# A batch's maxima, units and evacuations placed anew over the 16 slots

## The diff under test

Where each slot had 4 maxima items and an interleaving by formula, a plan now lists every slot's steps by hand: S, unit parts, x (the next item of the stream) and PV. The stream is 18 items a group, the 16 maxima with RT behind the fifth and MT at the end, and a slot takes 2 to 8 of them. RT and MT move from the ps_u banks to the three ps_m banks. How many steps a unit's evacuation lags behind its last part is a table (LAG), and so is its bank. The stages of the layer norms, the routing and the selections get other slots, the eight exponentials of the selections are spread between S and M steps, SyncE's list of transfers puts the shift rows first and holds the stack copies of Q and K back in some slots, and the splitting of the weights at the start goes from one place into three slots of the first round, each waiting for its own weight. The diff is cut to this core.

```diff
@@ -53,90 +53,122 @@
...
-UNITS = [
-    [("V3", 0)],
-    [("RT0", 0), ("OUT0", -1)],
-    [("OUT1", -1)],
-    [("MT1", 0), ("OUT2", -1), ("OUT3", -1)],
-    [("Q3", 0)],
-    [("RT1", 0), ("K3", 0), ("ZT0", 1)],
-    [("ZT1", 1), ("ZT2", 1), ("ZT3", 1)],
-    [("MT2", 0), ("Q0", 1)],
-    [("K0", 1), ("EX", 2)],
-    [("RT2", 0), ("Q1", 1)],
-    [("SEL0T", 2), ("CONV", 2)],
-    [("MT3", 0), ("K1", 1), ("XCT", 2)],
-    [("Q2", 1), ("EXT0", 2)],
-    [("RT3", 0), ("K2", 1), ("V0", 1)],
-    [("SEL1T", 2), ("V1", 1)],
-    [("MT0", 1), ("V2", 1), ("EXT1", 2)],
+PLAN = [
+    "x S0 V3 V3 S1 x x V3 V3 x S2 S3 OUT0 x x OUT0 PV",
+    "S0 S1 OUT0 S2 x OUT0 x S3 OUT1 x x PV",
+    "OUT1 OUT1 x x x S0 OUT1 OUT2 S1 OUT2 S2 OUT2 S3 x OUT2 PV",
+    "S0 S1 x x OUT3 S2 S3 OUT3 PV",
+    "x x x OUT3 S0 OUT3 S1 x Q3 x S2 Q3 Q3 S3 x x Q3 x PV",
+    "S0 x S1 K3 x K3 K3 K3 x S2 x S3 ZT0 ZT1 PV",
+    "x S0 ZT2 ZT3 x S1 EX x Q0 Q0 S2 x S3 Q0 Q0 x PV",
+    "S0 S1 x K0 x S2 K0 S3 K0 x x PV",
+    "S0 S1 x K0 x CONV S2 CONV S3 x x x CONV PV",
+    "S0 x x S1 S2 x Q1 x S3 Q1 Q1 Q1 SEL0T x PV",
+    "S0 S1 XCT x S2 K1 K1 S3 x x K1 PV",
+    "S0 x x S1 K1 Q2 S2 x S3 Q2 Q2 Q2 x x PV",
+    "S0 EXT0 x S1 K2 x K2 K2 S2 K2 S3 x x x PV",
+    "S0 S1 V0 V0 x S2 x S3 V0 V0 x SEL1T x PV",
+    "S0 x V1 V1 S1 x V1 S2 S3 x x V1 EXT1 PV",
+    "x x S0 V2 V2 S1 S2 x V2 S3 x V2 PV",
 ]
-ORDER = [u for slot in UNITS for u in slot]
-BANK = {name: k % 2 for k, (name, _) in enumerate(ORDER)}
+OFFSET = {"V3": 0, "Q3": 0, "K3": 0, "EX": 2, "CONV": 2, "SEL0T": 2, "XCT": 2, "EXT0": 2, "SEL1T": 2, "EXT1": 2}
+OFFSET.update({f"OUT{j}": -1 for j in range(4)}, **{f"ZT{j}": 1 for j in range(4)},
+              **{f"{p}{j}": 1 for p in "QKV" for j in range(3)})
+ORDER = list(dict.fromkeys((name, OFFSET[name]) for slot in PLAN for name in slot.split() if name in OFFSET))
+BANK = {"V3": 1, "OUT0": 0, "OUT1": 1, "OUT2": 0, "OUT3": 1, "Q3": 0, "K3": 1, "ZT0": 0, "ZT1": 1,
+        "ZT2": 0, "ZT3": 1, "EX": 0, "Q0": 1, "K0": 0, "CONV": 1, "Q1": 0, "SEL0T": 1, "XCT": 1,
+        "K1": 0, "Q2": 1, "EXT0": 0, "K2": 1, "V0": 0, "SEL1T": 1, "V1": 0, "EXT1": 1, "V2": 0}
+LAG = {"V3": 4, "OUT0": 3, "OUT3": 4, "Q3": 4, "ZT0": 1, "ZT1": 4, "ZT2": 1, "ZT3": 0, "EX": 1, "Q0": 0, "K0": 1, "CONV": 1, "Q1": 0, "XCT": 0, "EXT0": 1, "K2": 1, "V0": 1, "SEL1T": 3, "EXT1": 4, "V2": 1}
 PARTS = {"Q": KT, "K": KT, "V": KT, "O": KT, "C": 3}
-MAX_STEPS = [[(1, s) for s in range(4, 8)], [(1, s) for s in range(8, 12)], [(1, s) for s in range(12, 16)],
-             [(2, s) for s in range(0, 4)]]
+GROUP_STREAM = [("M", s) for s in range(5)] + [("RT", 0)] + [("M", s) for s in range(5, 16)] + [("MT", 0)]
+STREAM_START = 21
 M_BANKS = 3
 DENSE = [(n, r) for n in range(B) for r in ((3,) if n % 2 == 0 else (2, 3))]
 PRODUCTS = 4
 BASES = 16
 GROUP_ROWS = HG * KT
-LN2_SLOT = [2, 4]
-NORM_SLOT = [4, 6, 9, 11]
-SIGN_SLOT = [5, 7, 10, 12]
-ROUTE_SLOT = [7, 9, 11, 14]
-PICK_SLOT = [8, 10, 13, 15]
-RELOAD_SLOT = 13
+RECIP_AT = 3
+LN2_SLOT = [2, 5]
+NORM_SLOT = [3, 6, 9, 11]
+SIGN_SLOT = [6, 9, 11, 12]
+ROUTE_SLOT = [7, 10, 12, 14]
+PICK_SLOT = [9, 11, 13, 15]
+RELOAD_SLOT = 14
+BASE_SLOT = [5, 8, 10, 13]
 IDS_SLOT = 0
-GATHER_SLOT = 3
+GATHER_SLOT = 2
 EMBED_SLOT = 5
-SEL_NORM_SLOT = [10, 13]
-STATS_SLOT = [15, 1]
-LN1_SLOT = 2
-Z_SLOT = [3, 4]
-SEL_EXP_SLOT = [9, 12]
-def interleave(a, b):
-    keyed = [((k + 0.5) / len(x), which, step) for which, x in enumerate((a, b)) for k, step in enumerate(x)]
-    return [step for _, _, step in sorted(keyed, key=lambda e: e[:2])]
+SEL_NORM_SLOT = [8, 11]
+STATS_SLOT = [14, 0]
+LN1_SLOT = 1
+Z_SLOT = [2, 3]
+SEL_EXP_TILES = [{} for _ in range(SLOTS)]
+SEL_EXP_TILES[7] = {2: (0, 0), 4: (0, 1), 5: (0, 2), 6: (0, 3)}
+SEL_EXP_TILES[10] = {2: (1, 0), 3: (1, 1), 4: (1, 2), 5: (1, 3)}
+WEIGHT_SLOT = [8, 11, 13]
 def order_of_slots():
-    slots = []
+    slots, at, parts = [], STREAM_START, {}
     for t in range(SLOTS):
-        parts = [("U", name, off, p) for name, off in UNITS[t] for p in range(PARTS.get(name[0], 1))]
-        maxima = [("M", *m) for m in MAX_STEPS[t % KT]]
-        rest = interleave(maxima[1:], parts)
-        few = 1 if len(rest) < 8 else 2
-        steps = [("S", 0), maxima[0], ("S", 1)] + rest[:2] + [("S", 2)] + rest[2:2 + few] + [("S", 3)] + rest[2 + few:]
-        slots.append((steps, [("PV",)]))
+        steps = []
+        for token in PLAN[t].split():
+            if token[0] == "S" and token[1:].isdigit():
+                steps.append(("S", int(token[1:])))
+            elif token == "x":
+                group, item = divmod(at, len(GROUP_STREAM))
+                steps.append((*GROUP_STREAM[item], group - t // KT))
+                at += 1
+            elif token == "PV":
+                steps.append(("PV",))
+            else:
+                parts[token] = parts.get(token, -1) + 1
+                steps.append(("U", token, OFFSET[token], parts[token]))
+        slots.append(steps)
+    assert at == STREAM_START + G * len(GROUP_STREAM)
+    assert all(parts[name] == PARTS.get(name[0], 1) - 1 for name, _ in ORDER)
     ordered = []
-    for steps, end in slots:
+    for steps in slots:
         outs = {}
         for k, (kind, *unit) in enumerate(steps):
             if kind == "U" and unit[2] == PARTS.get(unit[0][0], 1) - 1:
-                at = min(k + 2, len(steps))
+                at = min(k + LAG.get(unit[0], 2), len(steps) - 1)
                 for ahead in range(k + 1, at):
                     if steps[ahead][0] == "U" and BANK[steps[ahead][1]] == BANK[unit[0]]:
                         at = ahead
                         break
                 outs.setdefault(at, []).append(("E", unit[0], unit[1]))
-        ordered.append([s for k in range(len(steps) + 1) for s in outs.get(k, []) + steps[k:k + 1]] + end)
+        ordered.append([s for k in range(len(steps)) for s in outs.get(k, []) + steps[k:k + 1]])
     return ordered
 SLOT_STEPS = order_of_slots()
+def order_of_transfers():
+    slots, held = [], []
+    for t in range(SLOTS):
+        ends = [s for s in SLOT_STEPS[t] if s[0] in ("E", "MT", "RT")]
+        if t % KT == KT - 2:
+            now = [s for s in ends if s[0] != "E" or s[1][0] not in "QK"]
+            held = [s for s in ends if s[0] == "E" and s[1][0] in "QK"]
+        else:
+            first = [s for s in ends if s[0] == "MT"]
+            now = first + held + [s for s in ends if s[0] != "MT"]
+            held = []
+        slots.append(now)
+    return slots
+SP_UNITS = order_of_transfers()
...
+        def stream_group(b, g, item):
+            return next_group(b, g, item[2] - (item[0] == "RT"))
+        def stream_bank(item):
+            return ps_m[:, GROUP_STREAM.index(item[0:2]) % M_BANKS, :]
+        def wait_stream(pe, b, g, item):
+            n, sg = next_group(b, g, item[2])
+            at = len(GROUP_STREAM) * (G * n + sg) + GROUP_STREAM.index(item[0:2]) - M_BANKS
+            while at >= 0:
+                group, before = divmod(at, len(GROUP_STREAM))
+                kind, s = GROUP_STREAM[before]
+                if kind == "RT":
+                    group -= 1
+                if 0 <= group < G * B:
+                    if kind == "M":
+                        wait(pe, exp_sum_ready, GROUP_ROWS * group + s + 1)
+                    elif kind == "MT":
+                        wait(pe, shift_t_ready, group + 1)
+                    else:
+                        wait(pe, recip_t_ready, group + 1)
+                    return
+                at -= M_BANKS
...
                     g, kt = divmod(t, KT)
-                    if preparing(b, t, 5):
+                    if preparing(b, t, 9):
                         prepare()
+                    if b == 0 and t == 0:
+                        pe.wait_ge(setup_vec, 8)
                     for step in SLOT_STEPS[t]:
-                        mn, mg = next_group(b, g, step[1]) if step[0] == "M" else (B, 0)
-                        if present(mn):
-                            s = step[2]
-                            i, qt = divmod(s, KT)
-                            if s == 0:
-                                pe.wait_ge(q_stack_in, 80 * (G * mn + mg + 1))
-                                pe.wait_ge(k_stack_in, 80 * (G * mn + mg + 1))
-                            at = GROUP_ROWS * mg + s
-                            wait(pe, exp_sum_ready, 64 * mn + (at - M_BANKS + 1 if at >= M_BANKS else 0))
-                            mm(ps_m[:, at % M_BANKS, :], q_stack[0:SCORE_ROWS, mg, i, qt * P:(qt + 1) * P],
-                               k_stack[0:SCORE_ROWS, mg, i, :], start=True, stop=True).then_inc(max_mm, 1)
+                        if step[0] in ("M", "MT", "RT"):
+                            n, sg = stream_group(b, g, step)
+                            if not present(n):
+                                continue
+                            bank = stream_bank(step)
+                            if step[0] == "M":
```

(184 more changed lines are left out.)

7 lines of the change are left out of this document (4 added, 3 removed).

## The program it belongs to

```python
h = tok(x)                                     # (16, 512, 512): embedding, conv, two extensions
z = layernorm(h)
q, k, v = (z @ W.T + b for W, b in ((Wq, bq), (Wk, bk), (Wv, bv)))       # 16 heads of 32
scores = einsum('bhqd,bhkd->bhqk', q, k) / 32 ** 0.5
attn = einsum('bhqk,bhkd->bhqd', softmax(scores, axis=-1), v)
h = h + attn.reshape(B, S, 512) @ Wout.T + bout
return h + ffn(layernorm(h))                   # routing to 64 tiles, spline of 8 values per token
```

## Where the time went without the edit

| what | value |
|---|---|
| time, median of 3 | 2196.95 us |
| profiled execution, its own time | 2211.11 us |
| span of the profile | 2209.3 us |
| PE busy | 1926.1 us (87%) |
| PEld busy | 1142.0 us (52%) |
| DVE busy | 1609.9 us (73%) |
| ACT busy | 1609.6 us (73%) |
| POOL busy | 730.2 us (33%) |
| chain that ended last | PE 55%, DVE 19%, ACT 14%, issue 8%, POOL 3% |
| granted clock, mean | 0.928 |

### Profiler output for the unedited kernel

The page is one execution under the profiler, slowest core; times in us unless marked ns, Lnnn a source line. Parts: engine busy times, 40 slices in busy tenths (PEclk is TensorE's granted clock), DMA queues, the critical chain, the costliest instruction groups (busy, mean ns, idle before and its releaser), DMA issues.

```text
span 2209.3 us, 29383 instructions
## 1 busy us (share of the span) xinstructions
PE 1926.1 (87%) x8044; PEld 1142.0 (52%) x8044; DVE 1609.9 (73%) x3450; ACT 1609.6 (73%) x4084; POOL 730.2 (33%) x1164
## 2 busy tenths in 40 slices
PE   3889989898999889898989989898989999998195
PEld 1555455554555455555555554555555555543183
DVE  4465777877777787777777777778787777866677
ACT  2588777877878787778878787878788777874145
POOL 1010424233242424233242424242332423233447
PEclk7899999999999999999999999999999999999555
DMA  4424242424324242424334252424243342411234
GB/s 134 101 55 129 54 105 60 109 77 104 93 73 121 54 114 66 104 71 106 87 86 108 63 130 57 105 59 112 77 108 87 82 111 53 122 49 39 96 68 88
DMA packets 123700, 194.15 MB, mean 88 GB/s; under 512 B 40208, under 2 KB 44176, under 8 KB 119440
## 3 DMA queue, kind: packets, MB, share of 16 engines
q1 hardware_dynamic: 115728, 187.90, 32.4%
q0 software_dynamic: 7808, 4.36, 1.5%
HBM read 49.89 MB, written 40.53 MB: 41 GB/s over the span
## 4 chain that ended last, share of the span: by engine, by line
PE 55%; DVE 19%; ACT 14%; issue 8%; POOL 3%; DMA 0%; SPq 0%; POOLq 0%; ACTq 0%; DVEq 0%
PE ps_u L580 15%; PE ps_u L633 10%; PE ps_t L665 8%; PE ps_m L657 7%; PE ps_v L678 7%; ACT ps_m L814 5%; DVE minus_max L1097 4%; ACT prob L847 3%; ACT qk_hi L793 2%; POOL out_h L1335 2%; PE ps_u L614 2%; DVE qk_lo L943 2%; PE ps_u L574 2%; ACT sel L756 2%; PE ps_u L618 1%
## 5 line engine op out<-in xcount | busy, mean ns | idle before, releaser
L1097 DVE TENSOR_REDUCE minus_max<-ps_m 128x1 f32<-128x512 f32 x1024 | 689.9, 683 | 323.2 <-PE ps_m L657 320.1
L814 ACT ACTIVATE ps_m<-ps_m,minus_max 128x512 f32<-128x512 f32 x1024 | 677.1, 662 | 141.9 <-DVE minus_max L1097 136.6
L847 ACT ACTIVATE prob<-ps_t 128x512 f32<-128x512 f32 x1024 | 595.3, 595 | 232.0 <-PE ps_t L665 230.7
L657 PE MATMUL ps_m<-k_stack,q_stack 96*128 96x512 f32 x1024 | 480.5, 470 | 47.4 <-issue 38.9
L665 PE MATMUL ps_t<-q_stack,k_stack 98*128 98x512 f32 x1024 | 480.6, 470 | 13.3 <-ACT prob L847 11.4
L665 PEld LDWEIGHTS ps_t<-q_stack,k_stack 98*128 98x128 f32 x1024 | 200.4, 196 | 306.5 <-issue 225.7
L678 PE MATMUL ps_v<-prob,v 128*32 128x512 f32 x2048 | 290.7, 614 | 0.4
L657 PEld LDWEIGHTS ps_m<-k_stack,q_stack 96*128 96x128 f32 x1024 | 200.2, 196 | 142.3 <-issue 84.0
L1304 POOL TENSOR_TENSOR xf<-xf,onehot 128x512 f32<-128x512 f32 x64 | 76.5, 1195 | 559.2 <-DVE tile_idx L1043 559.2
L633 PE MATMUL ps_u<-wo,attn_t 128*128 128x512 f32 x512 | 247.3, 592 | 1.8 <-DVE attn_t L997 1.0
L814 ACT ACTIVATION_READ_ACCUMULATOR ps_m<-ps_m,minus_max 128x1 f32 x1024 | 210.8, 206 | 0.0
(11 more groups left out here) (186 smaller groups left out, 3203.5 us busy)
## 6 DMA issues: line engine op xcount, KB each, us to landing
out_h<-back_h SPq DMA_DIRECT2D x88, 256.0 KB, 3.4
q_stack<-qk_hi SPq DMA_DIRECT2D x256, 64.0 KB, 2.0
q_stack<-qk_lo SPq DMA_DIRECT2D x256, 64.0 KB, 2.0
q_stack<-q_stack SPq DMA_DIRECT2D x64, 256.0 KB, 3.4
k_stack<-qk_hi SPq DMA_DIRECT2D x256, 64.0 KB, 2.0
k_stack<-qk_lo SPq DMA_DIRECT2D x256, 64.0 KB, 2.0
k_stack<-k_stack SPq DMA_DIRECT2D x64, 256.0 KB, 3.4
recip<-recip_rows SPq DMA_DIRECT2D x256, 64.0 KB, 2.4
```

The source lines that it names most:

```text
L657: mm(ps_m[:, at % M_BANKS, :], q_stack[0:SCORE_ROWS, mg, i, qt * P:(qt + 1) * P], k_stack[0:SCORE_ROWS, mg, i, :], start=True, stop=True). ...
L814: a(bank, bank, ACT.Exp, bias=minus_max[:, g % 2, s:s + 1], accum_out=exp_sum[:, g % 2, s:s + 1]).then_inc(exp_sum_ready, 1)
L847: a(prob[:, i, :], ps_t[:, i % 2, :], ACT.Exp).then_inc(prob_ready, 1)
L1097: vec.tensor_reduce(minus_max[:, mg % 2, k:k + 1], ps_m[:, (GROUP_ROWS * mg + k) % M_BANKS, :], X_AXIS, ALU.max, negate=True).then_inc(max ...
```

## A guess before measuring

TensorE was taken to bound the kernel, idling in waits for ScalarE and VectorE. From 2197 us, 76 us of waits and 10 us at the start were subtracted, giving 2111 us, range 2065 to 2170 us.

## Measured

Change in run time: -7.0%.

The changed kernel takes 2048.58 us (median; 2046.1 to 2050.88) against 2198.34 us for the kernel before, a ratio of 0.9303 with a 95% interval of 0.9285 to 0.932: 150 us less, 62 us below the forecast of 2111 us and below its range of 2065 to 2170 us.

The account below looks back on a forecast made before the run.

Parts of the forecast that it names:

- TensorE bounds the kernel, and its idle time is a wait of an in-order queue for ScalarE and VectorE: 600 to 1600 us: TensorE busy for 915 of 1000 us, its 85 us idle being waits for the two other engines.
- The arithmetic stays, so the sum has only waits in it: All 16 batches keep the same matmuls, reductions and exponentials; the change only moves them, so no busy time was forecast to fall.
- Four waits of 7.9 us a batch can be taken as they stand, and 60% of them stay as gain: TensorE's waits of 24.0, 19.0, 10.3 and 9.7 us per 8 batches go; 60% kept over 16 batches gives 76 us.
- the two smaller waits: The 10.3 and 9.7 us per 8 batches among the four TensorE waits that the change was to remove.
- Eight items in one slot make ScalarE the slower one there, and give some back: In eight-item slots ScalarE has as much to do as TensorE, coupled by three ps_m banks; so only 60% stays.
- The transposes of the shifts behind the last maximum add no wait: Each stands 2 to 3 us of other TensorE work behind the last maximum, so no new wait should come.
- The start gives 10 of the 12.8 us of bias product and weight remainders, the tail nothing: Work run in a row from 39.6 to 52.4 us moves into or behind the front's gaps, gaining 10 us; tail untouched.
- Hand-placed evacuations could block the queues: Strongest opposing case: blocked ScalarE or VectorE and shared banks add 51 us, giving 2248 us; slower by over 1%: 0.08.

## Afterwards

### Why the prediction was too small

The cause of the measured 7% is that the work of ScalarE and VectorE is placed so that TensorE seldom meets a full queue: its idle time fell by 99 us over the span, and its busy time by 62 us, much of that because the clock no longer fell to half behind long waits. Three parts of the placement carry it. With 5 and 4 stream items in turn in every slot in place of 2 to 8 (maxima and two transposes, which then also fall elsewhere) the changed kernel takes 2127.4 in place of 2048.6 us; with the evacuations a fixed two steps behind their unit and the selections' exponentials in a block, 2114.7 us; with the layer norm's and the routing's stages in their old slots, 2059.2 us; with all three put back 2235.4 us, so that nothing of the gain is left, though units, banks and the start stay changed. What the three would give without these was not tried.

- **TensorE bounds the kernel, and its idle time is a wait of an in-order queue for ScalarE and VectorE.** Right. Idle time went from 10.4 to 4.2 us a batch at unchanged work of the two others, and one pause of 3.7 us a batch put into the changed kernel cost 80 us, so no slack stood behind it.
- **The arithmetic stays, so the sum has only waits in it.** This is the step that failed. TensorE's busy time for the same matmuls went from 112.2 to 108.1 us a batch, 62 us over the span, and the sum had nothing for it; of idle time it had 86 us, and 99 were measured. (These 161 us are 11 more than the 150 between the medians, as they are read from one profiled execution of each kernel.) Much of it is the clock: before the change it was at its lower level for 55 of 1000 us, behind the long waits, which takes away at most 27 us of work, 3.3 us a batch; after the change it stayed at the higher one. With one pause of 3.7 us a batch put into the changed kernel, matmuls came every 0.43 us for 3.3 us behind it, and then every 0.23 us; busy time rose by 1.7 us a batch. The Trainium skill ("TensorE: Matmul & The Clock Gate", section "Wait — 56ns, not 53.3ns?") puts the distance of matmuls of 512 columns at 426.7 ns at 1.2 GHz and 215.7 ns at 2.4 GHz; the trace agrees with 0.43 us at the lower level and has 0.23 us, slightly more, at the higher.
- **Four waits of 7.9 us a batch can be taken as they stand, and 60% of them stay as gain.** The size was near: 4.7 us a batch forecast, 6.2 measured. The reason was wrong, so that the size came near was luck. The waits named are where TensorE met the backlog, not what made it. With the wait of 24.0 us per 1000 for the selection alone removed from the kernel before, the maxima's waits for their banks rose from 3.3 to 31.0 us and the time went from 2201.6 to 2197.5 us; with the wait for the stacks removed as well it was 2208.9 us. Both edits put some work in the way of a later wait, and the two smaller waits were not removed by themselves, so this shows the two long ones only: taking them away, 43.0 of the 63 us, gave nothing.
- **Eight items in one slot make ScalarE the slower one there, and give some back.** Not borne out. The slot with eight items has no wait of TensorE's for its banks, which come to 1.5 us in 1000 in all. The uneven numbers, with the places that they give the transposes, are the largest single part: 79 us are lost without them. Of the 45.6 us that TensorE then waits for its banks, 18.3 lie in slots that got more items, half of it in one where ScalarE takes the exponentials of a selection, and 17.0 in a slot with the same number, in which a transpose came to lie elsewhere.
- **The transposes of the shifts behind the last maximum add no wait.** Not quite: the transposes wait 5.6 us per 1000 us (1.2 before) and the score matmuls 8.3 us for the DMA of their rows (none before), 2.1 us at the longest. These are 14 of the 37 us of idle time that are left.
- **The start gives 10 of the 12.8 us of bias product and weight remainders, the tail nothing.** Right: the first Q, K or V products start at 48.2 in place of 61.0 us, 12.8 us sooner, the first group of heads ends at 124.4 in place of 134.4 us, the stretch behind the last one is 182.3 against 181.6 us.
- **Hand-placed evacuations could block the queues.** They do the reverse: with all of them a fixed two steps behind their unit the changed kernel takes 2094.8 us, 46 us more.

What stays open is how the 4.1 us of busy time split exactly: at most 3.3 us are the clock (in the run with the pause 2.6 us so reckoned came with 1.7 us of busy time), and the rest may be short bubbles that count as busy (see below). What the choice of banks gives by itself was not tried.

### What to carry to other kernels

Where three engines run in order through one list of steps, read a long wait as the place where a backlog is met, and ask the chain what the releasing engine did in the 5 us ahead of it; taking the longest wait away alone gave 0.2% here, while fitting the items of each slot to what else the slot has, and placing each evacuation, gave 7%. Add to every wait of some 3 us the work behind it at half clock (1.7 us here for 3.7 us). A change of how many items a slot takes also moves which items they are, so look where the odd ones fall. Parts of such a placement should be timed together as well as alone: 156 us alone were 187 us together.

### What was not expected of the hardware

- The clock's part does not add up. With each of three parts put back alone the granted clock stayed at 0.99 or 1.00 over 1000 us, with all three it was 0.95, and busy time was 6.2 us a batch above that of the changed kernel. The lower clock accounts for at most 5.8 us of these, where the three runs with one part each have 1.2, 0.4 and 0.0.
- Waits well under 3 us can be followed by half clock. In the kernel before, all 8 waits of 3.0 us on the selection were. With all three parts put back no wait for the banks was longer than 2.1 us, yet 21 of the 25 waits of 1.7 to 2.1 us were; with 5 and 4 items in turn, 4 of the 9 waits of 1.9 us. Idle time of 64 us per 1000 us in waits of at most 1.5 us was not (clock 1.00, evacuations and exponentials put back).
- Busy time of TensorE hides short waits. Matmuls of 512 columns start every 0.23 us but are shown 0.39 us long, so a bubble below 0.16 us counts as busy. With the lags put back alone, busy time rose from 108.1 to 110.5 us a batch at a clock of 1.00, and idle time only from 4.2 to 5.0, of a batch that was 3.2 us longer. The Trainium skill ("Perfetto Trace Analysis", section "Identifying the Most-Contended Engine") says that the busy share of matmuls is not a good measure of how close a kernel is to roofline, as pipelined instructions look smaller in the trace. These rows agree that it misleads, but here the instructions look longer than their distance, 0.39 against 0.23 us.
